# Expert gathers written out and indexed by the token map itself; one attention product with v for two heads

## What was changed

In the expert stage, the 96 gathers of a half are written out one by one instead of in a loop of 16, and each takes its indices from a column of `r.token`; the copy into `idx`, the fence and the waits on the gathers' own semaphores are gone. In sink attention, one matmul multiplies v with the transposed probabilities of two heads (256 columns, in two pieces of 128) where two matmuls of 128 columns stood.

```diff
-                        for h in range(2):
-                            at = (2 * (k % 2) + h) * P
-                            for j in range(nk):
-                                for half in range(2):
-                                    rows = slice(half * DH, (half + 1) * DH)
-                                    last = pe.matmul(av[rows, at:at + P], v[:, blk - nk + 1 + j, 2 * (k >= 2) + half, :],
-                                                     probsT[:, (2 * m + half) % 4, h * nk + j, :], start=j == 0, stop=j == nk - 1)
+                        at = 2 * (k % 2) * P
+                        for j in range(nk):
+                            for half in range(2):
+                                rows = slice(half * DH, (half + 1) * DH)
+                                last = pe.matmul(av[rows, at:at + 2 * P].rearrange("p (h q) -> p h q", q=P), v[:, blk - nk + 1 + j, 2 * (k >= 2) + half, :],
+                                                 probsT[:, (2 * m + half) % 4, j:2 * nk:nk, :], start=j == 0, stop=j == nk - 1)
...
-                def gathers(t, first):
-                    for q in range(U // 4):
-                        for j in range(4 * q, 4 * q + 4):
-                            if not first:
-                                pool.wait_ge(gathered[j], t * 16 + gathered_before[j])
-                        pool.tensor_copy(idx[:, 4 * q:4 * q + 4], r.token[:, bass.DynSlice(t * U + 4 * q, 4)]).then_inc(idx_ready, 1)
-                        if not first:
-                            pool.wait_ge(x_turned, t * U - U + 4 * q + 4)
-                        pool.wait_ge(idx_ready, t * (U // 2) + 2 * q + 2)
-                        pool.tensor_tensor(fence[:, :], fence[:, :], fence[:, :], ALU.add).then_inc(idx_ready, 1)
-                        for j in range(4 * q, 4 * q + 4):
-                            pool.indirect_dma_start(out=rows[:, j, :], out_offset=None, in_=g.rows_dram,
-                                                    in_offset=bass.IndirectOffsetOnAxis(ap=idx[:, j:j + 1], axis=0)).then_inc(gathered[j], 16)
-                pool.memset(fence[:, :], 0.0).then_inc(idx_ready, 1)
-                gathers(0, True)
-                with pool.Fori(1, TILES // U) as t:
-                    gathers(t, False)
+                for n in range(TILES):
+                    if n >= U and n % 4 == 0:
+                        pool.wait_ge(x_turned, n - U + 4)
+                    pool.indirect_dma_start(out=rows[:, n % U, :], out_offset=None, in_=g.rows_dram,
+                                            in_offset=bass.IndirectOffsetOnAxis(ap=r.token[:, n:n + 1], axis=0)).then_inc(gathered[n % U], 16)
```

More of the change, by code:

```diff
@@ L1105, in sb @@
             return ctx.enter_context(nc.sbuf_tensor(f"{tag}_{name}", shape, dt))
-        idx = sb("tile_tokens", [P, U], U32)
-        fence = sb("tile_fence", [1, 1])
         rows = sb("tile_rows", [P, U, D])
@@ L1115, in experts @@
         b_rows, b_up, b_act, b_y = g.bank[0:2], g.bank[2:4], g.bank[4:6], g.bank[6:8]
-        idx_ready = S(tag + "_e_idx")
         gathered = [S(f"{tag}_e_gathered{j}") for j in range(U)]
```

## The program it belongs to

```python
def ffn_ref(x, ...):                       # called on layernorm(x), before and after the mixing block
    h = rmsnorm(x, attn_norm_w)
    q, k, v = split(h @ qkv_w + qkv_b)     # 16 query heads, 4 key/value heads, 64 wide; rope on q and k
    logits = einsum('bhqd,bhkd->bhqk', q, k) / sqrt(64)
    logits = where((j > i) | (i - j > 128), -inf, logits)
    attn = exp(logits - logaddexp(logsumexp(logits), attn_sink))
    y = einsum('bhqk,bhkd->bhqd', attn, v)
    x = x + (y @ proj_w + proj_b)
    h2 = rmsnorm(x, ffn_norm_w)            # 2048 rows
    topv, topi = top_k(h2 @ gate_w + gate_b, 4)          # 32 experts
    gw = softmax(topv)
    # sum over the 4 chosen experts of gw * (silu(g) * u) @ W_down[e],  (u, g) = h2 @ W_up[e]
    return x + y2
x = x + 0.5 * ffn_ref(layernorm(x), ...)
```

## Baseline

| | before |
|---|---|
| median of 3 runs | 1640.17 us (1638.98 to 1640.85) |
| the profiled execution | 1638.77 us, span 1637.0 us |
| mean granted TensorE clock | 0.857 |
| busy: TensorE matmul, VectorE, ScalarE, GpSimd | 1182.1, 1073.2, 779.8, 672.8 us |
| gathers of the expert stages (L1155) | 192, 183.6 us busy, mean 956 ns |
| products with v (L830) | 1792 passes, 129.4 us busy |
| chain that ended last | 4% of the span, GpSimd's gathers of the last combine stage (L1287) |

### One profiled run, no edit

One profiled execution on the slowest core, in us unless ns is written; L12 is line 12 of the kernel. 1 busy time (PEld: TensorE's weight loads), 2 busy tenths in 40 slices (PEclk: granted clock), 3 DMA queues, 4 the chain that ended last, 5 costly groups with the idle time before them and its releaser, 6 DMA issues. The chain is left out here.

```text
span 1637.0 us, 31015 instructions
## 1 busy us (share of the span) xinstructions
PE 1182.1 (72%) x9041; PEld 817.3 (50%) x9044; DVE 1073.2 (66%) x3902; ACT 779.8 (48%) x2297; POOL 672.8 (41%) x758
## 2 busy tenths in 40 slices
PE   2798999963688617979797775798999972788400
PEld 1475757652466403646464543476766661566300
DVE  4778787867555428686868645878787859454322
ACT  0565565651444305757576631556574742444200
POOL 0815142300477457373734002614233100677475
PEclk9799999995699958989898977899999985799755
DMA  4500000000143711010100000000000000244622
GB/s 106 197 2 1 2 1 2 1 2 26 45 100 97 69 26 27 14 27 14 27 14 14 1 0 1 1 1 2 2 1 1 2 27 0 67 102 93 58 53 66
DMA packets 59900, 52.91 MB, mean 32 GB/s; under 512 B 13426, under 2 KB 51956, under 8 KB 59764
## 3 DMA queue, kind: packets, MB, share of 16 engines
q0 software_dynamic: 10240, 20.99, 8.1%
q1 hardware_dynamic: 47588, 29.16, 6.1%
q10 hardware_dynamic: 1936, 1.07, 0.2%
HBM read 33.36 MB, written 15.73 MB: 30 GB/s over the span
## 5 line engine op out<-in xcount | busy, mean ns | idle before, releaser
L663 ACT ACTIVATE f_probs<-f_probs,f_neg_max 128x256 f32<-128x256 f32 (+1 forms) x512 | 238.8, 470 | 0.0
L1155 POOL DMA_INDIRECT f_tile_rows<-rows,f_tile_tokens x192 | 183.6, 956 | 51.5 <-issue 50.3
L520 DVE CUSTOM_DVE_ANT_0 f_probs<-bank,const_bf 128x256 f32<-128x256 f32 (+1 forms) x512 | 174.2, 384 | 10.7 <-PE bank L794 9.5
L811 PE MATMUL bank<-const,f_probs 128*128 128x128 f32 x896 | 156.2, 299 | 30.9 <-ACT f_probs L663 30.6
L615 POOL COPY f_spread<-f_scale 128x1024 f32<-128x1024 f32 x32 | 33.3, 1040 | 342.0 <-DVE f_scale L552 342.0
L530 DVE COPY f_probs_T<-bank 128x512 f32<-128x512 f32 (+1 forms) x192 | 119.3, 621 | 54.4 <-PE bank L830 49.7
L1239 DVE COPY f_tile_actT<-bank 128x128 f32<-128x128 f32 x192 | 55.9, 291 | 137.7 <-PE bank L1203 136.2
L811 PEld LDWEIGHTS bank<-const,f_probs 128*128 128x128 f32 x896 | 100.2, 147 | 71.6 <-ACT f_probs L663 43.3
L1198 PE MATMUL bank<-w_up,f_tile_rowsT 128*128 x384 | 135.8, 438 | 0.1
L830 PE MATMUL bank<-f_probs_T,f_v 128*64 128x128 f32 x1792 | 129.4, 286 | 0.5 <-ACT f_raw L685 0.4
L1223 ACT ACTIVATE f_tile_rowsT<-bank,col 128x128 f32<-128x128 f32 x192 | 70.5, 367 | 121.9 <-PE bank L1191 120.0
(11 more groups left out here) (287 smaller groups left out, 3004.1 us busy)
## 6 DMA issues: line engine op xcount, KB each, us to landing
expert_rows<-f_tile_y SPq DMA_DIRECT2D x192, 64.0 KB
w_up<-in_L_ffn_W_up SPq DMA_DIRECT2D x2, 2048.0 KB, 12.3
f_tile_rows<-rows,f_tile_tokens POOLq DMA_INDIRECT x192, 2.7
rows<-f_rms_rows SPq DMA_DIRECT2D x8, 256.0 KB, 2.6
l_own_a<-l_dup SPq DMA_DIRECT2D x16, 128.0 KB, 2.4
l_fetched_rows<-expert_rows,l_slots POOLq DMA_INDIRECT x64, 2.5
f_c_rows<-expert_rows,route_slot POOLq DMA_INDIRECT x64, 2.5
out_dram<-x SPq DMA_DIRECT2D x1, 1024.0 KB, 5.1
```

What stands on the lines that cost most here:

```text
L520: last = dve.tensor_tensor_reduce(out=probs[:, n % 4, h, 0:w], in0=scores[n % 4][:, h * w:(h + 1) * w], in1=mask, scale=-1.0, scalar=3.0e3 ...
L663: last = act.activation(probs[:, n % 4, h, 0:w], probs[:, n % 4, h, 0:w], ACT.Exp, scale=-1.0, bias=neg[:, blk, col:col + 1], accum_out=su ...
L811: last = pe.transpose(turned[n % 2][:, at:at + P], probs[:, n % 4, h, j * P:(j + 1) * P], ident)
L1155: pool.indirect_dma_start(out=rows[:, j, :], out_offset=None, in_=g.rows_dram, in_offset=bass.IndirectOffsetOnAxis(ap=idx[:, j:j + 1], axi ...
```

## Expected

GpSimd's gathers were taken to bound the expert stages, TensorE sink attention. Per half 7.2 us from gathers plus 0.6 at the start, 7.8, so 15.6 in all: 1640.2 - 15.6 = 1624.6 us; predicted 1624.5, range 1612 to 1635.

## Measured

Change in run time: -0.74%.

The changed kernel takes 1628.09 us (median of 4 runs, 1627.68 to 1628.36) against 1640.51 us before (4 runs): 12.4 us less, a ratio of 0.9926 with a 95% interval of 0.9914 to 0.9939. The profiled execution took 1628.3 us with a span of 1626.5 us and a mean granted TensorE clock of 0.856.

A forecast was written before the change was run, and what follows sets the result against it.

The forecast's parts named there:

- GpSimd sets the pace and TensorE keeps up: Expert stage: GpSimd's gathers limit it, no faster than 1.25 us a tile; TensorE waits for gathered rows in most stretches.
- 20.5 groups of 0.35 us: Expert stage: of 24 groups of four gathers a half, some 20.5 save 0.35 us each, 7.2 us a half.
- copy, fence and the loop's waits together cost the 0.35 us: Expert stage: four gathers take 5.35 us, written-out ones 5.0; index copy, fence and loop's waits cost the difference.
- the start of each stage would give 0.6 us: Start of each expert stage: losing a memset, a copy and a fence saves about 0.6 us a half.
- a tail bound by transfers keeps its length: End of the expert stage, from about 535 us, DMA engines full at 65 GB/s: starts earlier, same length.
- The reading of it as padding tiles that all name one row: Expert stage's tail: the transfers filling the DMA engines are probably padding tiles whose indices all name one row.
- the wider products with v change nothing: Sink attention: same columns in 8 passes of 256 instead of 16 of 128; nearly nothing, 0.1 us either way a product.
- The feared loss of overlap between the two column halves: Sink attention: wider passes stop overlapping, 0.85 us a product, 95 us in all, kernel near 1720 us; slower had chance 0.07.

## Looking back

### Why the time fell by 12.4 us where 15.6 were forecast

The main cause is GpSimd's pace in the two expert stages. It issued four gathers every 5.36 us before and every 5.01 us after (107.14 and 100.12 us for 20 groups), since the copy of four indices and the tiny fence operation no longer stand between them. With copy and fence put back into the written-out form the kernel took 1640.57 us, as good as the 1640.43 us of the kernel before on the same chip. (A first form of this, with the wait for a free buffer between copy and fence, was slower still, 1655.19 us; there a separate wait for the copy stood on GpSimd's sequencer.) With the new gathers alone, attention unchanged, the kernel took 0.9927 of the time before; the whole change took 0.9926. So the experts' part is the whole gain that can be measured.

Point by point:

- **That GpSimd sets the pace and TensorE keeps up** held. From the first to the 81st of the 96 gathers, about where the DMA engines fill up, each stage got 7.02 and 7.07 us shorter, where 7.2 us was forecast from 20.5 groups of 0.35 us. TensorE still waited for gathered rows, 47.7 us in all after and 53.8 us before.
- **That copy, fence and the loop's waits together cost the 0.35 us** held in sum and was too wide in its parts. Without the loop and its waits on the gathers' semaphores, but with copy and fence, four gathers still took 5.35 us. Loop and waits cost nothing that shows.
- **That the start of each stage would give 0.6 us** failed. From the write of the token map to the first gather it was 1.36 and 1.28 us before, and 1.25 and 1.17 after: 0.11 us a stage. The memset, copy and fence lay almost wholly inside a delay that the first gather has anyway; what that delay is was not tried.
- **That a tail bound by transfers keeps its length** held within what single executions tell: from the 81st gather on it took 40.33 us instead of 40.53 in the second half and 39.17 instead of 38.06 in the first, and with the new gathers alone 38.52 and 38.06. The reading of it as padding tiles that all name one row is shown: with 128 different rows named by the empty slots the kernel took 0.9804 of the time before, and the next stage came 9.9 us after the last gather instead of 20.4.
- **That the wider products with v change nothing** held within the measurement: alone they gave a ratio of 1.0005 (0.9996 to 1.0014), and a full product takes 1.02 us to the next group before and after. The feared loss of overlap between the two column halves, 0.85 us a product and 95 us in all, did not come.

In the two profiled executions the stages became 13.4 us shorter instead of 15.6: 1.0 us went at the two starts (2 x 0.6 forecast, 0.2 measured), 0.9 us in the tails, which differ as much between executions, and 0.3 us in the number and size of the groups. Between these 13.4 us and the 12.4 us of the medians lies one more microsecond. The trace after shows longer half-clock stretches in attention, at a granted clock of 0.57 instead of 0.72 and 0.79 in two of them. In the five traces with the wide products the first expert stage is reached 425.6 to 426.8 us after the start, in the two with the narrow ones 422.2 and 424.5 us after it. That points to a small cost of the wide products; it is not shown, as there is one trace of each kernel. The predicted range, 1612 to 1635 us, holds the measured time, but most of its width was meant for the products with v, and the largest error that is firm came from the starts.

### What to carry to other kernels

Where one engine issues a long row of small transfers and its neighbours wait for them, short helper instructions between the issues can cost their full length: here a copy and a fence, just under 0.2 us each, cost 0.35 us for four gathers. Count it only up to the point where something else takes over (here 40 of the 48 groups in the two stages), and look at the end of the stage for that: a wait that ended 20 us after the last issue, behind full DMA engines at a low rate, did not get shorter with faster issuing. Padding that points all its indices at one row can itself be that limit; spreading it over different rows was worth more here (some 20 us) than the change under study, although that run, which also moved a few used slots to other rows, shows the price and is not a finished kernel.

### What the runs showed of the hardware

- Gathers of padding tiles, whose indices all name one row of DRAM, filled the DMA engines: a share of 0.86 to 1.08 while 50 to 74 GB/s moved, against 0.33 at 90 GB/s near the end of the same stage when empty slots named different rows.
- A wait of GpSimd for its own copy delayed the issue when it was a separate instruction of its sequencer: with it four gathers took 5.72 us and the kernel 1.0104 of the time before; with the same wait on the fence itself, and the wait for the buffer moved to the copy, they took 5.36 us and the kernel 0.9999. That the separate instruction is the reason is read from the trace; no run changed it alone.
- Two matmuls in the two column halves overlapped as well at 256 columns as at 128: 1.02 us for a full product in both.
